# Front part of a two-layer graph kernel: VectorE takes halves 2 and 3 of the first norm ahead of the edge work, and SyncE's stores and loads are placed anew

## The diff under test

Two calls of `half_stats` move from behind the edge work to ahead of its wait for the edge loads. In SyncE's order, the frame tables' stores and loads both follow half 3 (they followed halves 1 and 2), and the record's store follows half 7 (it followed half 8). The penalties stay behind half 4.

```diff
-                between = {1: frame_stores, 2: frame_loads, 4: pen_stores, 8: record_store}
+                between = {3: lambda: (frame_stores(), frame_loads()), 4: pen_stores, 7: record_store}
                 for i in range(HALVES):
                     sp.wait_ge(s_relu, HALF * i + HALF)
                     sp.dma_start(half_of(h0_tab, i), ring[:, i % 4, :, :]).then_inc(s_h0[i % 4], 16)
@@ VectorE
+                half_stats(2)
+                half_stats(3)
                 dve.wait_ge(s_eload, 144)
                 step = [0]
...
                 V.tensor_reduce(out=span_m, in_=span_f, axis=AX.X, op=ALU.max).then_inc(s_ev, 1)
 
-                half_stats(2)
-                half_stats(3)
                 V.memset(rec_stage_i[:, NCH, :], 0).then_inc(s_sT, 1)
                 for j in range(2 * CT):
                     dve.wait_ge(s_eT, j + 1)
```

## The program it belongs to

```python
h = jnp.maximum(_layernorm(x, axis=-1), 0.0)
x = x + _L0_gnn_ref(h, W_neigh, W_self, b_self, src, dst)   # mean over incoming edges, two products
h = jnp.maximum(_layernorm(x, axis=-1), 0.0)
x = x + _L1_gnn_ref(h, src, dst, W0, al0, ar0, b0, W1, al1, ar1, b1)   # two attention layers
return x
```

## Where the time went without the edit

| What | Value |
|---|---|
| median of 3 runs | 6300.75 us (6293.42 to 6307.73) |
| the profiled execution, its own time | 6300.09 us |
| its span in the profile | 6298.3 us |
| mean granted TensorE clock | 0.916 |
| VectorE busy from 0 to 20 us, 20 to 40 us | 10.67 us, 17.02 us |
| first VectorE instruction after the front part | 153.06 us |

### One profiled run, no edit

How to read it: one execution, slowest core, us unless ns; L and a number is a source line. 1 busy time by engine, 2 the same in 40 slices (tenths; PEclk the granted TensorE clock), 3 DMA queues, 4 the chain that set the end, 5 groups by cost and what they waited for, 6 DMA issues and landing times. The chain is left out here.

```text
span 6298.3 us, 118926 instructions
## 1 busy us (share of the span) xinstructions
PE 4924.7 (78%) x24993; PEld 3830.7 (61%) x24993; DVE 4259.9 (68%) x12482; ACT 3874.5 (62%) x10738; POOL 4529.8 (72%) x4712
## 2 busy tenths in 40 slices
PE   1677777777777688888888888867888888888886
PEld 0566666665666466666666666655656666666664
DVE  6344444444444378888888877857888888888887
ACT  4555555555555367777777777756666666666664
POOL 0777777777777477777777777747777777777774
PEclk9888888888888799999999999988999999999998
DMA  7566666666665455555555555535555555555554
GB/s 222 167 177 179 177 178 176 177 177 179 177 177 176 122 141 148 150 150 150 149 148 149 150 150 148 147 103 143 147 145 148 144 148 149 144 149 148 144 147 114
DMA packets 656586, 977.95 MB, mean 155 GB/s; under 512 B 174316, under 2 KB 505707, under 8 KB 655757
## 3 DMA queue, kind: packets, MB, share of 16 engines
q0 software_dynamic: 225072, 627.70, 37.9%
q1 hardware_dynamic: 431270, 347.99, 17.6%
HBM read 786.14 MB, written 189.07 MB: 155 GB/s over the span
## 5 line engine op out<-in xcount | busy, mean ns | idle before, releaser
L1165 POOL DMA_INDIRECT slots<-z_tab,rec x3126 | 3035.7, 971 | 997.6 <-issue 940.5
L1338 PE MATMUL pair<-slots,onehot 128*128 128x260 f32 (+1 forms) x9408 | 2674.1, 427 | 605.0 <-DMA slots<-h_tab,rec 557.2
L1338 PEld LDWEIGHTS pair<-slots,onehot 128*128 128x128 f32 x9408 | 1851.3, 208 | 1002.1 <-issue 733.3
L1198 ACT ACTIVATE onehot<-lanes,rec 128x128 f32<-128x128 f32 x4704 | 1496.2, 390 | 1347.7 <-PE pair L1338 1336.2
L1165 POOL DMA_INDIRECT slots<-h_tab,rec x1563 | 1490.7, 954 | 629.8 <-issue 471.0
L1522 DVE SCALAR_TENSOR_TENSOR acc<-pair,rec,acc 128x260 f32 (+1 forms) x2352 | 1030.3, 478 | 667.8 <-PE pair L1338 630.2
L1629 DVE TENSOR_TENSOR slots<-slots,ps_w 128x1040 f32<-128x1040 f32 x784 | 941.5, 1222 | 94.9 <-PE ps_w L1415 83.0
L1386 PE MATMUL ps_x<-w_self_neigh,er_x 128*64 128x128 f32 x6272 | 842.8, 284 | 81.2 <-ACT w_self_neigh L1210 81.2
L1201 ACT ACTIVATE onehot<-onehot,one_c 128x512 f32<-128x512 f32 x1176 | 848.6, 722 | 38.2
L1386 PEld LDWEIGHTS ps_x<-w_self_neigh,er_x 128*64 128x64 f32 x6272 | 697.8, 141 | 201.1 <-ACT w_self_neigh L1210 156.7
L1371 PE MATMUL ps_d<-ident,onehot 128*128 128x128 f32 x1568 | 261.7, 293 | 161.2 <-ACT onehot L1201 160.9
(11 more groups left out here) (223 smaller groups left out, 5440.5 us busy)
## 6 DMA issues: line engine op xcount, KB each, us to landing
z_tab<-node_z SPq DMA_DIRECT2D x396, 132.0 KB
node_in<-hin_tab SPq DMA_DIRECT2D x398, 128.0 KB
slots<-z_tab,rec POOLq DMA_INDIRECT x3126
node_lhs<-x_tab SPq DMA_DIRECT2D x200, 128.0 KB
out<-wz SPq DMA_DIRECT2D x199, 128.0 KB
node_in<-x_tab SPq DMA_DIRECT2D x198, 128.0 KB
x_tab<-node_in SPq DMA_DIRECT2D x198, 128.0 KB
hin_tab<-er_x SPq DMA_DIRECT2D x198, 128.0 KB
```

Source lines behind the costliest of these rows:

```text
L1165: pool.indirect_dma_start(slots[:, k, t, 0:width], None, table, bass.IndirectOffsetOnAxis(ap=rec[:, c, t:t + 1], axis=0),).then_inc(s["row ...
L1198: nc.scalar.activation(onehot[:, b, t, :], lanes[:, :], ACT.Abs, bias=rec_f[:, c, col:col + 1]).then_inc(s["wz0"], 1)
L1338: last = T.matmul(banks[(QUADS * c + q) % BANKS][:, 0:cols_in], onehot[:, b, t, :], slots[:, k, q * QT + t, 0:cols_in], start=(t == 0), st ...
```

## Measured

| | before | after |
|---|---|---|
| median of 22 runs each | 6301.36 us (6293.39 to 6307.73) | 6291.57 us (6284.16 to 6310.03) |
| the profiled execution | 6300.09 us | 6310.03 us |
| its span | 6298.3 us | 6308.2 us |
| first VectorE instruction behind the front part | 153.06 us | 147.46 us |

What follows compares the result with a forecast made beforehand. VectorE's order was taken to bound the front at first, the last halves' transfers later. Work behind the edge work comes about 6.9 us earlier, less about 0.6 of lost head start, leaving about 6.3: 6294 us, 6284 to 6305.

Steps and rivals of the forecast that it cites:

- one term too small: End of the front: the record's earlier store adds hardly more than the 6 us, as the memset replaces vanished waits.
- The halves 2 and 3 wait for no load: VectorE before the edge work: two halves, 7.93 us, fill 6.91 us of idling; edge work starts about 1.0 us later.
- TensorE's transposes lose their head start: Behind the edge work: transposes no longer start ahead, costing about 0.6 us of 6.9; about 6.3 us remain.
- The record's store goes out at about 91 us: SyncE's queue: record some 15 us earlier, load of half 11 issued at about 109, landing at about 117.
- Half 11, the memset and halves 12 and 13 then bind VectorE: End of the front: VectorE bound until about 135 us, near 141 before, so the 6 us survive.
- The last load lands at about 128 us: End of SyncE's loads: 31.3 us behind the record's store before, 5.3 more now; does not bind.
- The way to slower: Behind the record's store: three loads each held about 15 us, front some 14 us later, 6315 us; slower 0.05.

## Looking back

### Why the prediction was right, with one term too small

The main cause: VectorE stood idle for 6.91 us until the edge lists had landed, and two halves of the norm that took 7.93 us later on now fill that gap. With this move alone the front part ended at 146.61 us, against 153.06 and 152.75 in two traces of the kernel before: 6.1 to 6.5 us less, and the time fell by a ratio of 0.9990 (0.9981 to 0.9999). The stages behind the front run the same instructions behind a barrier. The whole change measured 6291.57 us against 6301.36, ratio 0.9987 (0.9981 to 0.9993), inside the forecast of 6294 us (6284 to 6305) and inside the forecast "within 0.2%". The measured 8.2 us (4.4 to 12.0) can't be told from the 6 to 7 us that were forecast.

Two executions of the changed kernel were profiled, and two of the kernel before; they are called the first and the second trace here. The record is the staged edge data that SyncE stores to `rec_tab`; a half is one of the 14 parts of the first norm, numbered from 0.

Step by step:

1. *The halves 2 and 3 wait for no load, and the edge work starts about 1.0 us later.* Right: they started at 15.81 and 19.55 us with no wait for a load, and the edge work at 23.76 instead of 22.71.
2. *TensorE's transposes lose their head start, 0.6 us, so 6.3 us remain.* Right: the first copy of a transpose came at 40.94 instead of 47.16 us (6.2 less), with 0.53 us of waiting for TensorE in front of it, in the first trace.
3. *The record's store goes out at about 91 us, the next store is held, the load of half 11 is issued at about 109 and lands at about 117.* As told in the first trace: 91.87, 108.92 and 117.09. That it fits so closely is in part luck: in the second trace the record went out at 88.85 and half 11 started at 114.04, and the forecast had taken the times of the record and of the loads ahead of it from a single trace.
4. *Half 11, the memset and halves 12 and 13 then bind VectorE until about 135 us, so the 6 us survive and hardly more.* The chain is right: VectorE's last half ended at 135.5 and 132.4 us, against 141.1 and 140.8 before. Its size hangs on the trace: the first ended the front 5.6 us earlier (147.46), the second 8.3 us earlier than the second trace of before (144.41 against 152.75). The term that was too small is the record's earlier store, which the forecast counted as worth nothing. Measured against VectorE's move alone (146.61), the whole change lost 0.85 us in the first trace and gained 2.2 in the second. SyncE's order alone ended the front at 150.80, 2.0 to 2.3 us less than before.
5. *The last load lands at about 128 us, 36.6 behind the record, and does not bind.* Right: half 13 started without a wait. With the last memset moved ahead of half 11 it did wait for its load, and started at 124.60, 36.3 us behind the record's issue at 88.32.
6. *The way to slower: each of the loads behind the record held as long as the first, 14 us lost.* It did not come. Only one issue behind the record was held for long (10.15 us in the first trace, 7.72 in the second); halves 12 and 13 found their data there. By the forecast's own times (109 us, two further holds of 15, 8 to land, 4 of VectorE) this way would have cost about 10 us, not 14.

Why the record's place was worth so little: the end of the front followed the record's issue at a fixed distance, 47.0 to 47.1 us in three traces with the record behind half 8 and 55.6 in three with it behind half 7. The half whose load is first held behind the record started 25.1 to 26.1 us after the record's issue, in the traces of both kernels and of the two with only one of the orders moved. Before, this was half 12, and the front ended 20.9 to 21.2 us later; now it is half 11, with the memset and one more half behind it, and the front ended 30.4 us later. So the record's place one half earlier pays only where it goes out more than some 8.5 us earlier. Against VectorE's move alone, with the record at 99.59, it went out 7.7 us earlier in the first trace and 10.7 in the second.

Why the record's place matters: it is stored as 12672 rows of 160 bytes (1980 KB), it landed 19.8 us after its issue in both traces of the changed kernel, and the load of half 11 came in behind it. In the stretch after its issue the transfers moved 184 GB/s at a DMA share of 1.29, in the stretch behind that 333 GB/s at 1.02; in the second trace these rates were 219 and 316 (columns: window, its length, busy time and instructions of TensorE's matmuls, its weight loads, VectorE, ScalarE and GpSimd, granted clock, DMA share, GB/s; the changed kernel, first trace):

```profile
92.00:109.00 17.00, 0.00 (x0) 0.00 (x0) 14.16 (x46) 13.10 (x17) 0.00 (x0) 1.00 1.29 184
109.00:124.00 15.00, 0.00 (x0) 0.00 (x0) 5.58 (x20) 7.25 (x16) 0.00 (x0) 1.00 1.02 333
```

The Trainium skill, "DMA: Bandwidth & Descriptors", section "Why small descriptors are slow (HBM only)", says that each packet carries a fixed overhead that weighs most on short ones. The two rates above go that way. The same page of the Trainium skill, section "Queues, rings and completion order", says that on each DMA engine descriptors are consumed in ring order, and that the ordering of completions is not promised. The load of half 11, issued behind the record, landed behind it in both traces, which agrees with the ring order. That the issuing itself is held is seen in every trace: the next store could be issued only 17.0 to 18.4 us after the record's issue (with VectorE's move alone the record went out at 99.59 us, and that store was held until 117.65). What holds it no run shows.

Why the gain is not larger: in the changed kernel VectorE waits 4.33 to 7.28 us for half 11, and has a memset of 5.47 us with a pause of 1.30 right behind that half. With this memset and ScalarE's clearing put ahead of half 11, the front ended at 140.43 us, 4.0 to 7.0 us earlier still, and the wait was gone. So the transfers behind half 11's load did not bind the end of the changed kernel's front; the order of VectorE's work there did. With the memset moved they begin to: the last half then waited 0.37 us for its load.

Why the two traces of the changed kernel differ by 3.05 us at the end of the front: the load of half 9, which waits for an earlier store behind the penalties' transfers, was issued at 85.32 us in one and at 82.10 in the other. In the changed order the record follows half 7 and the load of half 10, and hangs on that chain. In the old order it waited for half 8's normalization, and a swing of the same size (91.53 and 88.45) moved the front by 0.31 us only. What made the transfers 3 us slower in some executions stays open. The first traces of both kernels had them slow; with SyncE's order alone they were quick (the load of half 9 at 89.02 us), so its 2.0 to 2.3 us hold for that case only.

What stays open as well: whether the record's place is worth anything in the time. With SyncE's order alone the ratio was 0.9998 (0.9989 to 1.0007), which holds both 2 us and nothing, and the whole change (0.9981 to 0.9993) can't be told from VectorE's move alone (0.9981 to 0.9999).

### What to carry to other kernels

An engine's wait for a load is filled best with work whose own load was issued ahead of it: the gain is then the smaller of the wait and the work, less the head start that another engine had behind that work. Follow the gain to the end of the stage before counting it: a bulky store of short rows can set when the loads behind it land, and to issue it earlier pays only for what exceeds the work that comes to stand behind it. When a change is worth a thousandth of the time, compare the stage's end in two traces of each kernel, and the medians for the whole.

### What the runs showed that was not expected

Stages with the same instructions took between 6145.2 and 6160.7 us behind the front part in seven traces, a spread of 15.5 us and almost twice what the change brought. In the longest of them the gathers from `z_tab` took 974 ns on average, in the others 970 to 972, and there are 3126 of them; whether they set the length of these stages no run shows.

An issue on SyncE's queue can be held for 15 us: in the kernel before, 14.98 us for the store behind the record, although half 9, which it stores, had been normalized at 109.06 us and the issuing began at 109.08. The load of half 12, next in SyncE's order, went out only after it.
